# Graph attention layer: where in the SyncE queue each adjacency load is issued

**Profiler page.** The page is one execution under the profiler, slowest core; times in us unless marked ns, Lnnn a source line. Parts: engine busy times, 40 slices in busy tenths (PEclk is TensorE's granted clock), DMA queues, the critical chain, the costliest instruction groups (busy, mean ns, idle before and its releaser), DMA issues.

```text
span 462.3 us, 9329 instructions
## 1 busy us (share of the span) xinstructions
PE 440.7 (95%) x3812; PEld 397.1 (86%) x3812; DVE 412.7 (89%) x416; ACT 399.5 (86%) x326; POOL 297.8 (64%) x169
## 2 busy tenths in 40 slices
PE   5988896999999999999999999999999999999994
PEld 4976785899999999999999999999999999889883
DVE  4965999999999999999999999999999999998401
ACT  2945969999999999999999999999999999998600
POOL 0000102226999999999888877665555999999625
PEclk9998999999999999999999999999999999999998
DMA  7991379999999999999999999999999999997961
GB/s 246 402 414 82 60 102 298 270 249 305 281 289 277 272 295 277 273 285 292 280 286 278 253 255 272 272 273 301 287 274 280 283 283 265 275 214 156 193 145 57
DMA packets 164650, 117.33 MB, mean 254 GB/s; under 512 B 147840, under 2 KB 160512, under 8 KB 160512
## 3 DMA queue, kind: packets, MB, share of 16 engines
q1 hardware_dynamic: 163920, 116.67, 98.8%
q10 hardware_dynamic: 688, 0.07, 0.1%
HBM read 75.83 MB, written 4.19 MB: 173 GB/s over the span
## 4 chain that ended last, share of the span: by engine, by line
PE 69%; SPq 15%; DMA 7%; DVE 3%; ACT 2%; issue 2%; POOL 1%; POOLq 0%; DVEq 0%; ACTq 0%
SPq L234 10%; PE ps L713 9%; PE ps L714 9%; PE ps L727 9%; PE ps L726 9%; PE ps L725 9%; PE ps L719 9%; PE ps L698 8%; DMA eT<-rows 5%; PE ps L665 4%; SPq L242 4%; PE ps L651 2%; PE ps L638 2%; DMA out_dram<-o_sb 1%; DVE e L506 1%
## 5 line engine op out<-in xcount | busy, mean ns | idle before, releaser
L499 DVE CUSTOM_DVE_ANT_0 e<-mask,nd_row 128x4096 f32<-128x4096 bf16 x30 | 133.6, 4452 | 1.0
L308 POOL TENSOR_SCALAR o_sb<-y,mv,rstd 128x256 f32<-128x256 f32 x32 | 99.7, 3116 | 51.4 <-DMA out_dram<-o_sb 50.1
L713 PE MATMUL ps<-h_hi,eT 128*128 128x256 f16 x560 | 125.6, 275 | 2.8 <-DMA eT<-rows 2.8
L726 PE MATMUL ps<-h_lo,eT 128*128 128x256 f16 x464 | 126.5, 273 | 0.0
L725 PE MATMUL ps<-h_hi,eT 128*128 128x256 f16 x464 | 126.5, 273 | 0.0
L727 PE MATMUL ps<-h_hi,eT 128*128 128x256 f16 x464 | 126.5, 273 | 0.0
L714 PE MATMUL ps<-h_lo,eT 128*128 128x256 f16 x560 | 125.6, 275 | 0.0
L389 ACT ACTIVATE e<-e,ebias 128x4096 f32<-128x4096 f32 x32 | 118.9, 3717 | 0.2
L381 ACT ACTIVATE e<-e,s_col 128x4096 f32<-128x4096 f32 x32 | 118.8, 3711 | 0.0
L303 POOL TENSOR_TENSOR rstd<-veps,powers 128x1 f32<-128x1 f32 x32 | 97.8, 3057 | 11.2 <-DVE veps L542 11.0
L522 DVE TENSOR_TENSOR rows<-e,rows 128x2048 f16<-128x2048 f32 x33 | 76.7, 2324 | 7.4 <-ACT rows L402 7.4
(11 more groups left out here) (71 smaller groups left out, 456.0 us busy)
## 6 DMA issues: line engine op xcount, KB each, us to landing
e<-in_adj_dram SPq DMA_DIRECT2D x32, 2048.0 KB, 8.8
eT<-in_x_dram SPq DMA_DIRECT2D x8, 512.0 KB, 9.0
xr<-in_x_dram SPq DMA_DIRECT2D x32, 128.0 KB, 8.5
out_dram<-o_sb SPq DMA_DIRECT2D x32, 128.0 KB, 8.4
eT<-rows SPq DMA_TRANSPOSE x66, 5.2
w_sb<-in_L_gnn_W_dram SPq DMA_DIRECT2D x1, 256.0 KB, 3.8
ident<-in_identity_dram ACTq DMA_DIRECT2D x1, 64.0 KB, 6.6
eT<-nd_row SPq DMA_TRANSPOSE x4, 4.9
```

The source lines that it names most:

```text
L308: nc.gpsimd.tensor_scalar(o_sb[:, t % 2, :], y[:, r, :], mv[:, r, 0:1], rstd[:, r:r + 1], ALU.subtract, ALU.mult).then_inc(norm_done, 1)
L499: nc.vector.tensor_tensor_reduce(out=e32[:, t % NS, :], in0=mask[:], in1=nd_row[:], scale=1.0, scalar=3e38, op0=ALU.add, op1=ALU.min, accu ...
L713: nc.tensor.matmul(sums, hiT[:, j, :], h_hi[:, j, :], start=(j == 0), stop=False)
L726: nc.tensor.matmul(sums, hiT[:, j, :], h_lo[:, j, :], start=False, stop=False)
```

**Starting point.**

| what | value |
|---|---|
| median of 3 runs (lowest to highest) | 466.65 us (464.14 to 466.72) |
| profiled execution: time, span | 464.05 us, 462.3 us |
| PE (TensorE matmul) busy | 440.7 us, 95% |
| DVE (VectorE) busy | 412.7 us, 89% |
| ACT (ScalarE) busy | 399.5 us, 86% |
| POOL (GpSimd) busy | 297.8 us, 64% |
| DMA traffic | 117.33 MB, mean 254 GB/s |
| chain that ended last | PE 69%, SPq (SyncE's queue) 15%, DMA 7% |
| adjacency load, issue to landing (median) | 8.8 us |
| DMA transpose out of rows, issue to landing (median) | 5.2 us |

**Reference program.**

```python
h = x @ W.T                                   # x (4096, 256), W (256, 256)
src = h @ a1
dst = h @ a2
e = leaky_relu(src[:, None] + dst[None, :], negative_slope=0.2)
e = where(adj == 0, -9e15, e)                 # adj (4096, 4096) int32
attention = softmax(e, axis=1)
out = layernorm(x + attention @ h)
```

**Modification.** In the loop over tiles, the load of a new adjacency tile is issued between the two transposes of a tile. In iteration t it is tile t + 3 (before: t + 4), from iteration 1 on, so that it waits for the low part of tile t - 1. The four loads ahead of the loop stay.

```diff
             for t in range(NT):
                 turn_hi(t)
+                if t >= 1 and t + NS - 1 < NT:
+                    load(t + NS - 1)
                 turn_lo(t)
-                if t + NS < NT:
-                    load(t + NS)
                 if t >= 5:
                     store(t - 5)
```

**Estimate beforehand.** It took TensorE as full, with SyncE's queue close behind: 25 turns of 12.6 us from tile 3, plus 5.2 us to landing, put tile 28's high transpose 6 us late. It forecast 472.5 us, range 465 to 483.

**After the run.** Change in run time: +2.2%.

The kernel became slower: 476.18 us median of 4 runs (475.14 to 479.03) against 466.69 us (464.14 to 467.42) before, a ratio of 1.0219 with a 95% interval of 1.0172 to 1.0267. The profiled execution took 476.66 us, with a span of 474.9 us. The work is the same (9329 instructions and 117.33 MB in both pages, TensorE busy for 442.4 us against 440.7), so nearly all of the added time is waiting.

A forecast was written before the change was run, and what follows sets the result against it.

The forecast's parts named there:

- The bound: TensorE, 320 to 360 us: busy for all 40.00 us, about 1 us of transpose waits to win; SyncE's queue close behind.
- The turn: SyncE queue, saturated turn: from about 12.4 us to 12.4 to 13.1, taken as 12.6; tile 28's high transpose at 412.2 us.
- two of its terms: SyncE turn: 9.2 us from load start to end of held transpose, plus 1.0 us for store and x load behind it.
- the idle time of the early turns: SyncE queue, early turns: this idle time goes, since the hold now starts right behind the high transpose; no size given.
- The step that was short: Tile 28's high transpose: issued at 412.2 us, plus 5.2 us to landing gives 417.4, 6 us late for TensorE.
- The other side: High transpose, free of the hold, lands early; turn at or under 12.3 us, TensorE sets the end at 466 us.

**Why the prediction was right, and where its sum was short.**

**The main cause.** A transpose issued right behind an adjacency load is held on the SyncE queue until the load has nearly landed, 7.3 to 9.1 us in the changed kernel; one such hold ended at 309.75 us, and VectorE began on that load at 309.98. Before the change the store and the x load were issued ahead of the held transpose, where they delay the end of its hold by about 1.0 us (9.7 against 8.7 us from the start of the load); after it they come behind the held low transpose, in the open, and take 1.3 us there. In the middle of the loop the queue's turn, from one tile's transfers to the next one's, grew from 12.35 to 12.72 us, where TensorE needs 12.23 us for a tile, and TensorE's waits for transposes from 100 to 430 us grew from 0.8 to 7.5 us. With the load left between the transposes and only those two moved back ahead of the low one, these waits fell to 1.5 us and the loss fell from 2.19% (interval 1.72 to 2.67) to 0.54% (0.25 to 0.83). With only those two exposed and the load in its old place, the kernel lost 1.67% (1.06 to 2.28). A second part is one wait of TensorE for the first low transpose that stands behind a load: 4.8 us at tile 1, and 4.6 us with the two moved back. What it is worth stays open.

**The bound.** The prediction held that TensorE was full and nothing could be gained, and that SyncE's queue stood close behind. Right: after the change TensorE was busy for 35.95 of the 40.00 us from 320 to 360 us, where it had been busy throughout, and in that stretch it waited for transposes alone.

**The turn.** The prediction took 12.6 us out of a sum of 12.4 to 13.1 and put the high transpose of tile 28 at 412.2 us. Measured: 12.64 us from tile 3 to tile 28, and 413.49 us. That the total is so close is luck in part, for two of its terms missed. It carried over 9.2 us from the start of a load to the end of the held transpose, read from one turn with the store and the x load under the hold, and added 1.0 us for them in the open, as though they had cost nothing under it. In the middle of the loop the first piece measured 9.7 us with them under the hold and 8.7 us without, and in the open they took 1.3 us. The errors nearly cancel: 10.0 us in place of 10.2. With only those two exposed in the kernel before, the turn grew by 0.55 us and not by 1.0, as the hold ended 1.0 us sooner. The prediction also said that the idle time of the early turns goes. Right: before, SyncE stood idle for 5.05 us between the load at 91.58 us and the transpose at 97.16, and after the change for 0.05 us between such two; from tile 3 to tile 8 the turn was 11.55 us before and is 12.50 us after (97.48 to 159.97 us).

**The step that was short.** The last term put the end 6 us later, from the high transpose of tile 28: 412.2 plus 5.2 us to landing, against 411.44 us before. TensorE did not wait there: its first matmul on that transpose ran at 423.87 us, right behind the one before it. It waited for the low transposes, 12.4 us, against 1.4 us for high ones, since the load now stands ahead of each low one. That of tile 28 was issued at 417.00 us and took 10.59 us to land. Its matmuls began 12.56 us later than before, not 6; the median rose by 9.5 us. With the load ahead of each high one, and the store and the x load exposed, TensorE waited 12.9 us for high ones and never for low ones. So the predicted 472.5 us is 3.7 us under the measured 476.18: the mechanism was named, but the arrival that mattered was the low part's, and the wait of 4.8 us at tile 1 stood in no term of the sum.

**The other side.** The strongest case against was that the turn stays at or under 12.3 us, so that TensorE still sets the end. With the change alone it did not. With the store and the x load moved under the drain the turn is 12.35 us, and the time lies within 1% of before.

**What did not matter.** VectorE began to wait for loads (9.2 us in all, 15 times), and the profile's rows put the holds of the low transposes down to VectorE. With the mask computed without the loaded tile, so that the output was not the reference's, these waits were gone and the time was 477.0 us against 476.18. The Trainium skill, "Perfetto Trace Analysis", section "DMA Instruction — HWDGE (DVE, Sync)", says that the row of such a DMA begins once its semaphores are met and ends when the sequencer is free again, while the data movement is outside it. This case agrees on both counts: a load held the queue for 0.5 to 1.3 us and landed after 8.9, and a low transpose whose data was ready at 296.20 us, before its row began at 301.25, was held for 8.50 us all the same.

**What to carry to other kernels.**

In a queue that issues everything in order, look for the issue that is held by the transfer ahead of it, and try the small, ready transfers between the two. There they were cheaper here, though not free: a store and an x load cost about 1.0 us of the turn ahead of the held transpose and 1.3 to 1.4 us behind it. Moving a load past one transfer also changes which transfers lie under its drain, so sum the whole turn of the queue, and ask which arrival the bottleneck engine will then wait for. A row of waits that names an engine is an inference: check by tile whether the named operation is the one that was needed.

**What the runs showed of the hardware.**

The hold of a transpose behind a load depends on when the load began. In the kernel before, a transpose that was issued 5 us after its load, at 97.16 us, was held for 2.86 us, and one right behind its load, at 288.21 us, for 7.65 us; their holds ended 8.4 and 9.2 us after the start of the load. A plain store or x load right behind the same load was issued in about 0.4 us.

A store or an x load of 128 KB landed after 8.4 and 8.5 us (medians) where it was issued right behind an adjacency load, and after 2.3 and 2.7 us once it came behind the held transpose. Earlier landing brought no time; the cheaper place is the one where they landed late. The page's rows after the change:

```profile
xr<-in_x_dram SPq DMA_DIRECT2D x32, 128.0 KB, 2.7
out_dram<-o_sb SPq DMA_DIRECT2D x32, 128.0 KB, 2.3
```

The 4.8 us stall of TensorE at tile 1 was followed by a lower clock. The granted clock was 1.00 (2.4 GHz) from 78 to 81.5 us; after 4.80 us without a matmul it was 0.54 from 86.5 to 89.8 us, which is the lower level (1.2 GHz) for nearly all of that stretch, and 1.00 again from 89.8 us on. 16 matmuls took 3.38 us there where the same group took 1.92 us at 427.63 us. The window (length, busy us and instructions of PE, PEld, DVE, ACT, POOL, then clock, DMA share, GB/s):

```profile
86.50:89.80 3.30, 3.29 (x17) 2.42 (x18) 3.27 (x2) 3.30 (x4) 0.23 (x1) 0.54 1.26 233
```

The Trainium skill, "DMA: Bandwidth & Descriptors", section "Issuing engines are not separate DMA queues", calls the time to initiate a DMA usually small beside the transfer. Here it is small too, 0.4 to 0.6 us beside transfers of 2.3 and 2.7 us. Yet the place of two such initiations in the queue made most of a 2% loss, as the queue had no idle time left to take them up.
